# Transposing the second product's integers by DMA, SBUF to SBUF, in a fused attention and feed-forward kernel

### What does this kernel compute?

```python
def activation_quant(x):
    scale = 127.0 / jnp.clip(jnp.max(jnp.abs(x), axis=-1, keepdims=True), EPS_Q)
    return jnp.clip(jnp.round(x * scale), -128, 127) / scale

def bit_linear(x, w, b, dim_in):
    x_norm = simple_rms_norm(x, dim_in)
    return jnp.einsum('bsd,od->bso', activation_quant(x_norm), weight_quant(w)) + b

x = x + _L0_xattn_ref(ctx, ctx, _layernorm(x), ssm_kernel, D, 8)   # k = v = ctx
h = bit_linear(_layernorm(x), w1, b1, 512)          # 512 -> 2048
h = jax.nn.gelu(h, approximate=False)
x = x + bit_linear(h, w2, b2, 2048)                 # 2048 -> 512
```

### What was edited?

For the 14 tiles that go through the pipeline's loop body, the transposes of `gq` are issued as two DMA transposes per tile on SyncE's queue, from `gq` to `gq_t`, each of 128 x 1024 bf16 (256 KB). TensorE's 16 transposes and ScalarE's two copies per tile are gone. Each DMA waits for its half of `gq`, the first also for the second product of the tile before. In SyncE's order the store of an older tile stands between the wait for the first half and its DMA, and the load of the residual between the wait for the second half and its DMA. The second product waits for the DMAs' semaphores, and so does VectorE before it writes `gq` again.

```diff
+            def wait_for_gq(j, p, half, others):
+                t = 2 * j + p
+                sp.wait_ge(gq_ready, 2 * t + half + 1)
+                if half == 0 and others:
+                    sp.wait_ge(second_ready, t)
+
+            def turn_g(half):
+                sp.dma_start_transpose(gq_t[:, half * KB // 2:(half + 1) * KB // 2, :],
+                                       gq[:, half * INNER // 2:(half + 1) * INNER // 2]).then_inc(gq_t_in[half], 16)
...
-                if first and convolve:
...
-                        load_band(pair, parity)
-                        load_residual(pair, parity)
-                if second and not (isinstance(j, int) and 2 * j + p == 2):
-                    pair, parity, _ = before(j, p, 3)
-                    store(pair, parity)
+                ahead = first and convolve and not (isinstance(j, int) and 2 * j + p == TILES - 1)
+                start = isinstance(j, int) and 2 * j + p == 2
+                if ahead:
+                    load_band(*before(j, p, -1)[:2])
+                if second:
+                    wait_for_gq(*before(j, p, 2)[:2], 0, not start)
+                    if not start:
+                        store(*before(j, p, 3)[:2])
+                    turn_g(0)
+                    wait_for_gq(*before(j, p, 2)[:2], 1, not start)
+                if ahead:
+                    load_residual(*before(j, p, -1)[:2])
+                if second:
+                    turn_g(1)
...
             def second_product(j, p, blocks):
...
                 if blocks[0] == 0:
-                    pe.wait_ge(gq_t_ready, 2 * t + 1)
+                    pe.wait_ge(gq_t_in[0], 16 * (t + 1))
                     pe.wait_ge(g_ready, NCH * t + 3)
                 for kb in blocks:
                     if kb == KB // 2:
-                        pe.wait_ge(gq_t_ready, 2 * t + 2)
+                        pe.wait_ge(gq_t_in[1], 16 * (t + 1))
...
-                if second:
-                    turn_g(*two_, 0)
                 if convolve:
                     convolve_head(*now, 1, range(2, 3))
...
-                if second:
-                    turn_g(*two_, 1)
                 if second:
                     second_product(*two_, range(0, KB // 2))
...
-                if second:
-                    place_g(*two_, 0, start != 2)
...
-                if second:
-                    place_g(*two_, 1, True)
...
             def quantise_g(j, p, half, others):
                 t = 2 * j + p
                 dve.wait_ge(g_rounded, 2 * t + half + 1)
-                if others and half == 0:
-                    dve.wait_ge(gq_turned, 2 * t)
+                if others:
+                    dve.wait_ge(gq_t_in[half], 16 * t)
```

More of the change, by code:

```diff
@@ L231, in build @@
         gq_turned = sem("gq_turned")
+        gq_t_in = sem2("gq_t_in")
         gq_t_ready = sem("gq_t_ready")
@@ L371, in iteration @@
                     load_x_and_c(j + 1, p)
-                if first and convolve:
-                    pair, parity, _ = before(j, p, -1)
-                    if not (isinstance(j, int) and 2 * j + p == TILES - 1):
-                        load_band(pair, parity)
-                        load_residual(pair, parity)
-                if second and not (isinstance(j, int) and 2 * j + p == 2):
-                    pair, parity, _ = before(j, p, 3)
-                    store(pair, parity)
+                ahead = first and convolve and not (isinstance(j, int) and 2 * j + p == TILES - 1)
[12 more added lines that the diff above has]
+                    turn_g(1)
             load_weights(range(6, 10))
@@ L470, in turn_tokens @@
                 if others:
-                    pe.wait_ge(gq_t_ready, 2 * t)
+                    pe.wait_ge(xq_t_ready, t)
                 for kb in range(LB + 1):
@@ L649, in drain @@
                         if p == 1 and n == 1:
-                            pe.wait_ge(gq_t_ready, 2 * (TILES - 2) + 1)
+                            pe.wait_ge(gq_t_ready, 1)
                         else:
@@ L773, in round_g @@
                                      ).then_inc(g_rounded, 1)
[L775 to L781, removed]
             place_c(0, 0)
@@ L839, in place_last_half @@
                 t = 2 * j + p
-                act.wait_ge(gq_turned, 2 * t + 2)
+                act.wait_ge(gq_turned, 4)
                 act.wait_ge(second_ready, t)
@@ L1295, in iteration @@
                 if second:
-                    quantise_g(*two_, 1, True)
+                    quantise_g(*two_, 1, start != 2)
                 if start == 1:
@@ L1352, in quantise_last @@
                                 ).then_inc(half_rounded, 1)
-                dve.wait_ge(gq_turned, 2 * t)
+                if p == 0:
+                    dve.wait_ge(gq_t_in[0], 16 * t)
+                    dve.wait_ge(gq_t_in[1], 16 * t)
+                else:
+                    dve.wait_ge(gq_turned, 2)
                 dve.wait_ge(half_rounded, p + 1)
@@ L1363, in place_half @@
                 t = 2 * j + p
-                dve.wait_ge(gq_turned, 2 * t + 2 - half)
+                dve.wait_ge(gq_turned, 2 * p + 2 - half)
                 dve.wait_ge(second_ready, t)
```

### Where does the old version spend its time?

How to read it: one execution, slowest core, us unless ns; L and a number is a source line. 1 busy time by engine, 2 the same in 40 slices (tenths; PEclk the granted TensorE clock), 3 DMA queues, 4 the chain that set the end, 5 groups by cost and what they waited for, 6 DMA issues and landing times.

```text
span 405.4 us, 6816 instructions
## 1 busy us (share of the span) xinstructions
PE 362.0 (89%) x1844; PEld 223.5 (55%) x1874; DVE 380.3 (94%) x859; ACT 254.8 (63%) x495; POOL 213.4 (53%) x235
## 2 busy tenths in 40 slices
PE   1796999998989899999989899999989899999394
PEld 0574657565655556565655556565655556575142
DVE  5899999999999999999999999999999999999873
ACT  2775967584848476574848475675848475665561
POOL 6501828284573739284663739283664738249300
PEclk9998899999999999999999999999999999999889
DMA  7769880221414130311313130311313110000002
GB/s 195 248 214 312 229 209 15 70 62 52 107 52 106 52 103 2 103 52 52 103 52 103 52 103 4 107 43 54 101 52 103 52 52 22 33 26 0 26 2 53
DMA packets 18020, 34.24 MB, mean 84 GB/s; under 512 B 2441, under 2 KB 2441, under 8 KB 18002
## 3 DMA queue, kind: packets, MB, share of 16 engines
q1 hardware_dynamic: 18002, 34.03, 29.5%
HBM read 29.73 MB, written 4.29 MB: 84 GB/s over the span
## 4 chain that ended last, share of the span: by engine, by line
PE 49%; DVE 29%; issue 12%; ACT 4%; DMA 2%; POOL 2%; SPq 0%; DVEq 0%; POOLq 0%
PE ps_y L449 20%; PE ps_f L489 9%; PE ps_f L517 8%; DVE gq L1162 7%; DVE z L1028 3%; DVE x L1060 3%; DVE z L1032 2%; PE ps_f L491 2%; DVE folded_head L1043 2%; DVE gmaxs L1133 2%; PE ps_t L421 2%; PE ps_b L504 2%; PE ps_t L432 1%; DMA gq_t<-in_L_ffn_w 1%; DVE folded_head L1044 1%
## 5 line engine op out<-in xcount | busy, mean ns | idle before, releaser
L449 PE MATMUL ps_y<-prod,band 128*128 128x320 f32 x640 | 188.3, 441 | 0.0
L449 PEld LDWEIGHTS ps_y<-prod,band 128*128 128x128 f32 x640 | 119.4, 193 | 43.6 <-issue 1.7
L882 POOL TENSOR_TENSOR prod<-c_ext 128x1024 f32<-128x1024 f32 x31 | 78.3, 2548 | 1.8 <-ACT c_ext L676 1.8
L1162 DVE TENSOR_SCALAR gq<-g 128x1024 bf16<-128x1024 f32 x28 | 62.6, 2238 | 0.0
L489 PE MATMUL ps_f<-w1s,xq_t 128*128 128x512 bf16 x225 | 60.8, 380 | 1.8 <-ACT xq_t L726 1.0
L909 POOL TENSOR_TENSOR folded_head<-folded_head 128x96 f32<-128x96 f32 x31 | 12.6, 407 | 91.5 <-DVE folded_head L1051 90.3
L1028 DVE TENSOR_TENSOR z<-ps_y,q_ext 128x256 f32<-128x256 f32 x128 | 53.2, 416 | 1.7 <-PE ps_y L449 1.1
L1032 DVE TENSOR_TENSOR z<-ps_y,q_ext 128x256 f32<-128x256 f32 x128 | 53.1, 415 | 0.5
L517 PE MATMUL ps_f<-w2s,gq_t 128*128 128x512 bf16 x210 | 52.2, 379 | 0.7
L747 ACT ACTIVATE g<-ps_f,unit 128x512 f32<-128x512 f32 x60 | 41.0, 683 | 9.5 <-PE ps_f L491 9.3
L772 ACT ACTIVATE g<-g,magic,to_int 128x1024 f32<-128x1024 f32 x29 | 34.5, 1235 | 19.2 <-DVE to_int L1102 19.2
(11 more groups left out here) (140 smaller groups left out, 556.0 us busy)
## 6 DMA issues: line engine op xcount, KB each, us to landing
band<-kern_reversed SPq DMA_DIRECT2D x32, 256.0 KB, 4.0
c_in<-in_ctx SPq DMA_DIRECT2D x16, 256.0 KB, 3.9
x_in<-in_x SPq DMA_DIRECT2D x16, 256.0 KB, 3.6
g<-in_L_ffn_w SPq DMA_DIRECT2D x8, 512.0 KB, 4.9
x_res<-in_x SPq DMA_DIRECT2D x16, 256.0 KB, 3.4
out<-y_out SPq DMA_DIRECT2D x16, 256.0 KB, 3.2
y_out<-in_L_ffn_w SPq DMA_DIRECT2D x4, 512.0 KB, 6.0
gq_t<-in_L_ffn_w SPq DMA_DIRECT2D x4, 512.0 KB, 6.6
```

What stands on the lines that cost most here:

```text
L449: last = nc.tensor.matmul(ps_y[lb][:, 0:NPR], band[p][:, head, at:at + P], prod[p][:, mb, head, :], start=(mb == 0), stop=(mb == lb))
L882: pe_.tensor_tensor(*products_of(p, half), ALU.mult).then_inc(prod_ready[half], 1)
L1162: v.tensor_scalar(gq[:, at], g[:, at], MAGIC, 127.0, ALU.subtract, ALU.min).then_inc(gq_ready, 1)
```

### How long did it take before?

| | |
|---|---|
| time, median of 3 runs | 407.09 us (407.01 to 407.75) |
| the profiled execution: its own time, and its span | 407.15 us, 405.4 us |
| busy: PE, DVE, ACT, POOL | 362.0 (89%), 380.3 (94%), 254.8 (63%), 213.4 (53%) us |
| granted TensorE clock, mean | 0.983 |
| chain that ended last | PE 49%, DVE 29%, issue 12%, ACT 4%, DMA 2%, POOL 2% |
| quantisation of a half of g, L1162, DVE | x28, 62.6 us, mean 2238 ns |
| PE transposes of gq, L504 | x224, 17.3 us, mean 220 ns |
| copies to gq_t, L780, ACT | x28, 28.4 us, mean 1014 ns |
| DMA queue q1 | 34.03 MB, 29.5% of 16 engines' span |

### What was expected?

VectorE (busy 21.67 of 22 us) was nearest to bounding, TensorE next (20.87). The second product's start 2.1 us later, less 0.8 absorbed, left 1.3 us on 14 tiles, 18 us: 425 us, range 407 to 475.

### Did it help?

Run time went up by 3.6%.

| | before | after |
|---|---|---|
| time, median | 407.42 us (407.01 to 408.44, 4 runs) | 422.98 us (420.55 to 427.52, 4 runs) |
| ratio to before | | 1.036, 95% interval 1.028 to 1.044 |
| the profiled execution: its own time, its span | 407.15 us, 405.4 us | 427.52 us, 425.7 us |
| granted TensorE clock, mean | 0.983 | 0.956 (0.964 to 0.971 in the other three runs) |

The kernel became slower by 3.6%. The profiled execution of after is the slowest of its four, with the lowest mean clock, so it is read for what one tile costs, and not for how often the clock falls.

A forecast was written before the change was run, and what follows sets the result against it.

The forecast's parts named there:

- SyncE issues the store first, 0.62 us, so the DMA goes out about 0.7 us after the integers: SyncE's queue: first half of gq seen at 205.44, store issued first (0.62 us), transposing DMA issued at about 206.1.
- The DMA lands 5 us after its issue: First half's transposing DMA: plain DMAs' 3.2 to 4.0 us plus a quarter or more; lands at about 211.1.
- The product starts 2.1 us later, 0.8 us of it is absorbed, 1.3 us a tile remain: Second product: 2.1 us later, perhaps 0.8 swallowed by VectorE's queued work and small slack; 1.3 us on 14 tiles, 18 us.
- all but vanishes: Low-latency case of the transposing DMA: at 3.5 us the loss all but vanishes.
- upper end: High-latency case of the transposing DMA: at 8 us the loss is about 5 us a tile, near 475 us.
- TensorE is there at about 207 and idles: TensorE ahead of the second product: without its own transposes it arrives at about 207 and idles until the DMA lands.
- the latency term: Second product's wait for the transposing DMA, taken as 5 us: 1.3 us a tile on 14 tiles, 18 us.
- The second half costs nothing more: Second half's DMA: lands near 213.8; product's first half and last convolution row fill the time to 215.
- VectorE leaves 0.3 us a tile to be won: Steady part: VectorE busy 21.67 of 22 us, leaving about 0.3 us a tile, some 5 us over 14 tiles.
- 403 us as the way to the faster side: DMA lands within 3 us, TensorE has 1.24 us less to do, VectorE's idle closes: 403 us; chance of faster 0.13.
- ScalarE's copies are worth nothing by themselves: ScalarE, busy for 13.88 us, doesn't bound, so removing its two copies of about 1 us gains nothing by itself.

### Why the prediction came out right, and where it didn't

The main cause first. The second product waits for the first DMA transpose of each tile: it starts 4.83 us after the first half of its integers is ready, against 3.50 us with TensorE's transposes and ScalarE's copies. With every wait for the integers taken away and all DMAs left in place, the kernel took 406.9 us, as before. The wait costs in two ways. It lengthens a ring of dependences to 23.40 us a tile where the kernel had run at 22.67, and it leaves TensorE idle for about 3 us, after which its clock is in some tiles granted at half speed. With the transpose issued ahead of the store the kernel took 411.2 us, with TensorE also kept busy by 32 transposes of no use ahead of the wait 408.1 us (before the change, on that chip: 406.4 us), so the two together are the cause of nearly all of the loss of 15.6 us. That the clock is a cause of its own is shown by a pair with plain copies in place of the transposes: 422.7 us, and 409.9 us with TensorE kept busy.

The forecast was 425 us, 407 to 475; measured were 423.0 us. The direction and the place of the wait were right; the nearness of the number is in part luck, as two errors offset each other. Point by point:

- "SyncE issues the store first, 0.62 us, so the DMA goes out about 0.7 us after the integers": right, and an important term. The store took 0.65 us and the DMA went out 0.96 us after the integers. With the two issues exchanged it went out after 0.11 us, landed 0.4 us sooner, and the loss was 4.9 us for 15.6.
- "The DMA lands 5 us after its issue": wrong, the mis-sized term. It was 3.5 us for the first half's DMA. The estimate put a quarter or more on plain DMAs of the same size (3.2 to 4.0 us) for the transposing and for the store's packets ahead, 1.0 to 1.8 us in all. Behind the store a plain SBUF-to-SBUF copy landed after 2.9 us, so the transposing costs 0.6 us; with the transposing DMA ahead of the store it was 3.1 us, so the store's packets cost 0.4 us. The two together are 1.0 us, within the estimate's surcharge; too high was what it stood on, loads and stores to and from memory, where a plain copy within SBUF landed after 2.4 us in the one tile that has no store ahead.
- "The product starts 2.1 us later, 0.8 us of it is absorbed, 1.3 us a tile remain": measured 1.33 us later, about 0.6 us absorbed, 0.73 us remain at full clock. That gives 10 us on 14 tiles, not 18. The 1.33 us came out of a DMA of 3.5 us, at which the prediction had said that the loss "all but vanishes": its own sum gives a start 0.7 us later there. It had left out 0.3 us between the integers and the store's issue and 0.35 us between the landing and the product. Its upper end also doesn't follow from its sum, which gives 4.3 us a tile at 8 us of latency, or some 467 us, and not 475.
- The clock was left out. The step "TensorE is there at about 207 and idles" stopped at the idle time itself. In the profiled execution, the slowest of four, the clock fell in six of 11 tiles and cost 10.7 us, more than the ring (8.0 us). In the median of all four some 5 us are left for it, as an estimate: 15.6 us less 10 for the ring. With TensorE kept busy, and nothing else changed, no product ran at the lower clock and the kernel took 419.9 us, a gain within the spread of the runs; in its profiled execution two DMAs landed late and lengthened their tiles. The forecast's 425 us was close by luck: the latency term, 18 us for some 10, was too large by not much more than what the clock, left out, was worth.
- "The second half costs nothing more": right, in the changed kernel TensorE never waited for it.
- "VectorE leaves 0.3 us a tile to be won", and 403 us as the way to the faster side: wrong. With no wait for the integers at all, the tiles still took 22.64 to 22.71 us. TensorE's saved 1.24 us turned into a wait of 1.3 us for VectorE's products. The idle 2% of VectorE in its busy row was not time that TensorE's transposes had caused.
- "ScalarE's copies are worth nothing by themselves": consistent with that run, in which they are gone too.

The Trainium skill, in "TensorE: Matmul & The Clock Gate", Part 1, says that idling takes TensorE's clock from 2.4 to 1.2 GHz and that work brings it back. The trace agrees where the clock fell: 2.91 us idle, then a granted clock of 0.59 and 0.56, then 1.00 once TensorE was at work again; another tile of the same execution idled for 2.94 us and kept 1.00. In "VectorE: DVE Perf Modes", "The three transpose paths", it lists 1309 ns for the DMA transpose of one 128x128 bf16 block and 390 ns for TensorE's. Eight blocks one after another would be 10.5 us by that, as an estimate; here one DMA of eight blocks landed in 3.5 us behind a store, and TensorE turned eight in 0.62 us. The measurement decides: the figure for one block doesn't scale by blocks.

### What carries over to other kernels?

Before moving work to a queue, write down when the consumer starts now and when it would start then; the work removed from an engine is worth nothing if the engine then waits, and here a store's issue and a DMA, 4.8 us in all, stood where 3.5 us had stood, most of it until the second half was quantised, for which the product no longer waits. Where a latency is on the chain, what stands ahead of it in the issuing queue is on the chain too: put the urgent DMA first. A latency is best estimated from a DMA of the same kind: within SBUF a plain copy landed after 2.4 us where the loads and stores took 3.2 to 4.0 us. And when a change makes TensorE idle for 2 to 3 us in a tile, price the matmuls behind the gap at half clock in some of the tiles, here 1.3 to 2.9 us each.

### What did the runs show of the hardware?

- A transposing DMA of 128 x 1024 bf16 from SBUF to SBUF occupied SyncE's queue for 1.3 us; a plain one took 0.6 us. Behind a store of 256 KB in the same queue they landed 3.5 and 2.9 us after issue, without the store ahead 3.1 and 2.4 us (the last in one tile only, the first of the loop). 28 transposing DMAs added 29,600 packets under 512 B; with nobody waiting the kernel took 406.9 us, as before, and with both causes of the loss taken away and the DMAs in use 0.4% more than before.
- After idle times of 2.0 to 3.4 us the clock fell in some tiles and not in others: a product behind 2.94 us of idling ran at full clock, another behind 2.91 us in the same run at half. With plain copies in place of the transposes it fell in 7 of 14 products after 2.0 to 2.4 us of idling, and in others, after 2.2 to 2.6 us, it didn't; with the transpose issued ahead of the store it fell in 2 of 14 after 2.0 and 2.2 us. What decides in a single tile stays open.
- Single transposing DMAs landed late: a first half's after 5.3 us with TensorE kept busy, for 3.5 us in most tiles, and a second half's after 6.0 us with the transpose ahead of the store, for some 3.9 us. Each made its tile 1.7 to 1.8 us longer. Why wasn't tried.
- The spread between executions was 420.6 to 427.5 us for the change in 4 runs, against 405.7 to 409.0 us for before in 13 runs on one chip and 404.9 to 409.1 us in 18 on another.
